# The last two chunks of a Mamba scan: output projection, layer norm and router written out by hand

## What was changed

The end of stage 1 is taken out of the general schedule. Chunk 31's late sums are added one by one, the first as soon as its parts are ready. Its four tiles of y are turned into four PSUM banks that the scan no longer uses; DVE adds u * D to each and gates the last two, POOL the first two; the projection goes tile by tile (k) over four banks, one for each block of 128 tokens. x of chunk 31 is loaded into a buffer of its own (x_end); sums and statistics go block by block. Variance and shift are computed on DVE, the power on POOL. ACT normalizes two blocks, DVE two. Router matmuls of chunk 30 come behind the projection, those of chunk 31 in halves behind their transposes, all into one bank, and one softmax handles both chunks. The scan and the steps of all earlier chunks are the same.

```diff
@@ -213,11 +213,17 @@
         lg = a.sb("lg", [P, NB, 8])
         mx = a.sb("mx", [P, NB])
         ssum = a.sb("ssum", [P, NB])
+        lg_end = a.sb("lg_end", [P, 2 * NB, 8])
+        mx_end = a.sb("mx_end", [P, 2 * NB])
+        ssum_end = a.sb("ssum_end", [P, 2 * NB])
+        x_end = xin[0][:].rearrange("p k t -> p (k t)").rearrange("p (b f) -> p b f", b=NB)
+        x1t_end = xin[1]
         da = [a.ps(f"da{i}", [P, CH]) for i in range(DA_RING)]
         ht = [a.ps(f"ht{i}", [P, 512]) for i in range(HT_RING)]
         spare = [a.ps(f"spare{i}", [P, 512]) for i in range(SPARE)]
 
         S = a.sem
...
         te_passed, dve_passed, sp_passed, pool_passed = S("te_passed"), S("dve_passed"), S("sp_passed"), S("pool_passed")
         win_in, loaded, ident_ok = S("input_weights_in"), S("weights_loaded"), S("ident_ready")
         relu_ok, last_summed = S("first_relu_ready"), S("last_pairs_added")
@@ -237,6 +243,15 @@
         xin_in, xres_in, b_out, b_in = (
             [S(f"xin_in{i}") for i in range(2)], S("xres_in"), S("b_out"), [S(f"b_in{i}") for i in range(2)])
         x1_out, x2_out = d["x1_out"], d["x2_out"]
...
+        y_bank = [da[0], da[1], da[2], ht[0]]
+        o_bank = [ht[1], ht[2], spare[0], spare[1]]
+        t_bank, l_bank = [da[1], da[2]], da[0]
 
         def step_done(kind, i, c):
 
@@ -347,8 +362,17 @@
                     chunk(c, c % 2, (FR, P1, P2), c < n_chunks - 3)
                 chunk(n_chunks - 2, 0, (FR, P1, P2), False)
                 chunk(n_chunks - 1, 1, (P1, P2), False)
-                chunk(n_chunks, 0, (P1, P2), False, False)
-                chunk(n_chunks + 1, 1, (P2,), False, False)
+                s, v = pe_done("Z", 3, n_chunks - 2)
+                sp.wait_ge(s, v)
+                sp.dma_start(x_end, rows(d["x"], n_chunks - 1)).then_inc(x_end_in, 16)
+                sp.wait_ge(normed, n_chunks - 1)
+                sp.dma_start(rows(d["x1s"], n_chunks - 2)[:, :, 0:256], xres[:]).then_inc(x1_out, 16)
+                sp.dma_start(rows(d["acc"], n_chunks - 2), xres[:]).then_inc(x2_out, 16)
+                sp.wait_ge(norm_act, 2)
+                sp.sem_inc(sp_passed, 1)
+                sp.wait_ge(norm_dve, 2)
+                sp.dma_start(rows(d["x1s"], n_chunks - 1)[:, :, 0:256], xres[:]).then_inc(x1_out, 16)
+                sp.dma_start(rows(d["acc"], n_chunks - 1), xres[:]).then_inc(x2_out, 16)
 
 
             @block.gpsimd
@@ -468,8 +492,13 @@
                     chunk(c, c % 4, (FR, P1, P2), True)
                 chunk(n_chunks - 2, 2, (FR, P1, P2), False)
                 chunk(n_chunks - 1, 3, (P1, P2), False)
-                chunk(n_chunks, 0, (P1, P2), False, False)
-                chunk(n_chunks + 1, 1, (P2,), False, False)
+                rstd_and_shift(n_chunks)
+                pool.wait_ge(silu_z, n_chunks)
+                for i in range(2):
+                    pool.wait_ge(y_done, i + 1)
+                    pool.tensor_tensor(g[:, i, :], g[:, i, :], sz[1][:, i, :], ALU.mult).then_inc(gated_pool, 1)
+                pool.wait_ge(stats_end, 3)
+                pool.tensor_tensor(rstd[:], ve[:], half[:], ALU.pow).then_inc(rstd_ok, 1)
 
 
             @block.scalar
@@ -648,8 +677,23 @@
                     chunk(c, c % 2, (FR, P1, P2))
                 chunk(n_chunks - 2, 0, (FR, P1, P2))
                 chunk(n_chunks - 1, 1, (P1, P2))
-                chunk(n_chunks, 0, (P1, P2), False)
-                chunk(n_chunks + 1, 1, (P2,), False)
+                for m, b in (x for slot in sorted(SCALE_AT) for x in SCALE_AT[slot] if x[0] >= slot[0]):
+                    scale_by_c(n_chunks - 1, 1, m, b)
+                for i in range(NB):
+                    other("norm", i, n_chunks, 0)
+                for i in range(2):
+                    evacuate("T", i, n_chunks, 1)
+                act.wait_ge(x1_out, 16 * (n_chunks - 1))
+                act.sem_inc(act_passed, 1)
+                act.wait_ge(x2_out, 16 * (n_chunks - 1))
+                act.wait_ge(stats_end, 4)
+                for b in range(2):
+                    act.activation(xres[:, b, :], x_end[:, b, :], ACT.Identity, bias=shift[:, b:b + 1],
+                                   scale=rstd[:, b:b + 1]).then_inc(norm_act, 1)
+                act.wait_ge(t_done, 1)
+                act.copy(x1t_end[:, 0, :], t_bank[0][:]).then_inc(x1t_act, 1)
+                act.wait_ge(sm_end, 2)
+                act.activation(lg_end[:], lg_end[:], ACT.Exp).then_inc(exp_end, 1)
 
 
             @block.tensor
@@ -754,7 +798,7 @@
                     def steps_of(c, here, ahead):
                         steps = [x for x in STEPS if (ahead if x[1] in AHEAD else GROUP[x[1]] in here)]
                         if c == n_chunks:
-                            steps = [(0, kind, i) for _, kind, i in sorted(steps, key=lambda x: GROUP[x[1]] != P2)]
+                            steps = [(0, kind, i) for _, kind, i in steps if kind == "T"]
                         return steps
 
                     todo = steps_of(c, groups, ahead)
@@ -809,8 +853,49 @@
                     chunk(c, c % 2, (FR, P1, P2), (FR, P1, P2), True)
                 chunk(n_chunks - 2, 0, (FR, P1, P2), (FR, P1, P2), False)
                 chunk(n_chunks - 1, 1, (P1, P2), (FR, P1, P2), False)
-                chunk(n_chunks, 0, (P1, P2), (P1, P2), False, False)
-                chunk(n_chunks + 1, 1, (P2,), (P1, P2), False, False)
+                chunk(n_chunks, 0, (P2,), (P1, P2), False, False)
+
+                def last_scores_of(tile, c):
+
+                    for b in c:
+                        for k in range(2):
+                            o = (2 * (b % 2) + k) * P
+                            last = te.matmul(l_bank[:, (b // 4 * 4 + b % 4) * 8:(b // 4 * 4 + b % 4) * 8 + 8],
+                                             tile[:, (b % 4) // 2, o:o + P], gate[:, k, :], start=k == 0, stop=k == 1)
+                    last.then_inc(l_done, 1)
+
+                te.wait_ge(last_summed, TILES - FIRST_LATE)
+                for i in range(DT):
+                    for b in range(NB):
+                        last = te.transpose(y_bank[i][:, b * P:(b + 1) * P], acc[1][:, b, i * P:(i + 1) * P], ident[:])
+                    last.then_inc(y_turned, 1)
+                s, v = step_done("T", 1, n_chunks)
+                te.wait_ge(s, v)
+                for k in range(DT):
+                    if k < 2:
+                        te.wait_ge(gated_pool, k + 1)
+                    else:
+                        te.wait_ge(gated_dve, k - 1)
+                    for b in range(NB):
+                        last = te.matmul(o_bank[b][:, 0:256], g[:, k, b * P:(b + 1) * P], wo[:, k, :],
+                                         start=k == 0, stop=k == DT - 1)
+                        if k == DT - 1:
+                            last.then_inc(o_done, 1)
+                last_scores_of(x1t, range(4))
+                for j in range(2):
+                    for b in range(2):
+                        if j == 0:
+                            te.wait_ge(norm_act, b + 1)
+                        else:
+                            te.wait_ge(norm_dve, b + 1)
+                        for k in range(2):
+                            last = te.transpose(t_bank[j][:, (2 * b + k) * P:(2 * b + k + 1) * P],
+                                                xres[:, 2 * j + b, k * P:(k + 1) * P], ident[:])
+                    last.then_inc(t_done, 1)
+                te.wait_ge(x1t_act, 1)
+                last_scores_of(x1t_end, range(4, 6))
+                te.wait_ge(x1t_dve, 1)
+                last_scores_of(x1t_end, range(6, 8))
 
 
             @block.vector
@@ -913,33 +998,92 @@
                         dve.reduce_sum(ssum[:], lg[:], AX.X).then_inc(sm, 1)
                         dve.wait_ge(sm, r * SM + 4)
                         dve.reciprocal(ssum[:], ssum[:]).then_inc(sm, 1)
-                        if c > n_chunks:
-                            dve.wait_ge(sm, r * SM + 5)
-                            dve.tensor_tensor(d["scores"][:, bass.ds(r * NB, NB), :], lg[:],
-                                              ssum[:].unsqueeze(2).to_broadcast([P, NB, 8]), ALU.mult).then_inc(sm, 1)
-
-                def last_sums(c, q):
-
-                    dve.wait_ge(scaled, (c + 1) * N_ACT)
-                    dve.wait_ge(mac_done, (c + 1) * N_DVE)
-                    dve.wait_ge(acc_in, 16 * (c * (TILES - 1) + FIRST_LATE - 1))
+
+                def last_outputs():
+
+                    c, q = n_chunks - 1, 1
+                    left = [x for slot in sorted(MAC_AT) for x in MAC_AT[slot] if x[0] >= slot[0]]
                     for t in range(FIRST_LATE, TILES):
-                        dve.wait_ge(last_summed, t - FIRST_LATE)
+                        for n, b in [x for x in left if tile_of(*x) <= t]:
+                            mac(c, q, n, b)
+                        left = [x for x in left if tile_of(*x) > t]
```

(101 more changed lines are left out.)

## What the kernel has to compute

```python
def _mamba_fwd(...):                     # d_inner 512, 16 states
    ...
    y = jnp.moveaxis(ys, 0, 1)           # sum over the states of h * C
    y = y + ut * D_param
    out_z = y * jax.nn.silu(z)
    return jnp.einsum('bld,ed->ble', out_z, out_proj_w)
...
x = _layernorm(x + _mamba_fwd(x, ...))
scores = _softmax(x @ gate_w.T)          # 8 experts
vals, idx = jax.lax.top_k(scores.T, k)   # needs the scores of all tokens
...                                      # experts add to x at idx
x = _layernorm(x + ffn(x))
```

## Where the time went without the edit

| | |
|---|---|
| median of 3 runs | 4378.42 us (4373.82 to 4379.44) |
| profiled execution | 4373.12 us, span 4371.4 us |
| busy | PE 3529.9, DVE 3735.5, ACT 3512.9, POOL 3497.5 us |
| mean granted TensorE clock | 0.935 |
| last scan ends | 3294.07 us after the span's start |
| last step of the last softmax ends | 3339.37 us |

### Profiler output for the unedited kernel

The page is one execution under the profiler, slowest core; times in us unless marked ns, Lnnn a source line. Parts: engine busy times, 40 slices in busy tenths (PEclk is TensorE's granted clock), DMA queues, the critical chain, the costliest instruction groups (busy, mean ns, idle before and its releaser), DMA issues. The chain is left out here.

```text
span 4371.4 us, 58022 instructions
## 1 busy us (share of the span) xinstructions
PE 3529.9 (81%) x19574; PEld 2466.5 (56%) x19574; DVE 3735.5 (85%) x4778; ACT 3512.9 (80%) x5984; POOL 3497.5 (80%) x1791
## 2 busy tenths in 40 slices
PE   7788888888888788888888878788765499999990
PEld 3455555555555555555555555555554388888880
DVE  5899999999999999999999999999995665666535
ACT  5899999999999999999999999999871365655646
POOL 3899999999899999999999999999892355555533
PEclk9999999999999999999999999999976699999995
DMA  3667777767666777777766677777662233333328
GB/s 89 152 160 174 167 168 166 173 161 172 155 164 163 177 169 171 170 168 165 176 162 169 155 164 167 179 167 174 157 145 40 72 63 62 64 63 63 62 31 311
DMA packets 184229, 626.30 MB, mean 143 GB/s; under 512 B 33904, under 2 KB 99568, under 8 KB 128640
## 3 DMA queue, kind: packets, MB, share of 16 engines
q0 software_dynamic: 74688, 366.52, 42.7%
q1 hardware_dynamic: 104640, 239.32, 16.4%
q10 hardware_dynamic: 4608, 16.78, 0.9%
HBM read 221.47 MB, written 68.68 MB: 66 GB/s over the span
## 5 line engine op out<-in xcount | busy, mean ns | idle before, releaser
L440 POOL TENSOR_TENSOR dbu<-du,bb 128x2048 f32<-128x2048 f32 x511 | 2436.0, 4819 | 101.0 <-DVE h L855 77.2
L855 DVE TENSOR_TENSOR_SCAN h<-da,hlast,dbu 128x512 f32<-128x512 f32 x1536 | 1868.0, 1265 | 82.2 <-POOL dbu L440 57.7
L748 PE MATMUL ht<-ident,h 128*128 128x128 f32 x8192 | 1176.5, 288 | 463.3 <-DVE h L855 179.5
L496 ACT ACTIVATE da<-dl,negA 128x512 f32<-128x512 f32 x2048 | 1413.9, 702 | 119.1 <-DVE h L855 114.1
L748 PEld LDWEIGHTS ht<-ident,h 128*128 128x128 f32 x8192 | 964.2, 147 | 880.9 <-DVE h L855 320.6
L515 ACT ACTIVATE pair<-ht,ct 128x512 f32<-128x512 f32 x896 | 592.2, 688 | 122.3 <-DMA acc<-pair 65.5
L855 DVE TENSOR_TENSOR_SCAN h<-da,dbu 128x512 f32<-128x512 f32 x512 | 592.4, 1204 | 44.5 <-POOL dbu L440 22.8
L672 PE MATMUL spare<-xin,win 128*128 128x512 f32 x1024 | 497.1, 615 | 10.8 <-DMA xin<-in_xt 7.7
L681 PE MATMUL spare<-xh,conv 128*128 128x512 f32 x1024 | 463.7, 595 | 0.8 <-ACT xh L527 0.8
L1416 ACT ACTIVATE hraw<-f,b 128x512 f32<-128x512 f32 x256 | 176.5, 689 | 261.1 <-PE f L1474 245.0
L1345 POOL DMA_INDIRECT sums<-ot,idx x128 | 204.7, 1599 | 212.0 <-DVE ot L1646 182.7
(11 more groups left out here) (185 smaller groups left out, 5594.6 us busy)
## 6 DMA issues: line engine op xcount, KB each, us to landing
acc<-pair POOLq DMA_DIRECT2D x222, 1024.0 KB, 7.4
bb<-b_rows SPq DMA_DIRECT2D x128, 1024.0 KB, 6.5
acc<-acc POOLq DMA_DIRECT2D x64, 1024.0 KB, 8.1
dl<-du POOLq DMA_DIRECT2D x62, 512.0 KB, 5.8
xin<-in_xt SPq DMA_DIRECT2D x32, 512.0 KB, 5.0
xres<-in_x SPq DMA_DIRECT2D x32, 512.0 KB, 3.9
x_scores<-xres SPq DMA_DIRECT2D x32, 512.0 KB, 4.6
sums<-xres SPq DMA_DIRECT2D x32, 512.0 KB, 6.4
```

What stands on the lines that cost most here:

```text
L440: pool.tensor_tensor(dbu[n % 2][:], du[q][:], bb[part % 2][:, m:m + 1, :].to_broadcast([P, DT, CH]), ALU.mult).then_inc(dbu_done, 1)
L496: act.activation(da[DA_SLOT[m]][:], dl[q][:, dt, :], ACT.Exp, scale=negA[:, dt, n:n + 1]).then_inc(exp_done, 1)
L748: last = te.transpose(ht[HT_SLOT[m]][:, dt * P:(dt + 1) * P], h[n % 2][:, dt, b * P:(b + 1) * P], ident[:])
L855: dve.tensor_tensor_scan(h[n % 2][:, dt, :], da[DA_SLOT[n * DT + dt]][:], dbu[n % 2][:, dt, :], start, ALU.mult, ALU.add).then_inc(scan_do ...
```

## Measured

New time over old: 0.9986, so close to no change.

| | before | after |
|---|---|---|
| median of 19 runs each | 4376.29 us | 4369.86 us |
| ratio after / before | | 0.9986 (95% interval 0.9980 to 0.9992) |
| profiled execution, span | 4371.4 us | 4372.8 us |
| end of the last scan to end of the last scores ("the tail") | 45.30 us | 35.26 us |
| end of the last scores to start of stage 3 | 79.80 us | 79.80 us |

The kernel is faster by 0.14%, about 6.1 us by this ratio (3.5 to 8.8; the two medians differ by 6.4), and the tail is shorter by 10.0 us. The two profiled executions don't show the gain in their spans, because the scan loop before the tail ended 9 us later in the second. Most of that is scatter: the eight kernels profiled in this study ended their last scan anywhere between 3294.1 and 3303.1 us, and five with the same scan code and the same early load between 3297.7 and 3303.1.

The account below looks back on a forecast made before the run. One serial chain between last scan and expert selection, each engine waiting for another, was taken as the bound. 7.4 + 1.0 + 3.1 + 0.5 = 12.0 us less gave 4366.4 us, range 4361 to 4374.

Parts of the forecast that it names:

- the 0.2% that was thought the likelier case: Whole kernel: faster by over 0.2%, chance 0.70; within 0.2% had 0.27 and slower 0.03.
- The transposes of y can start 4.1 us earlier: Tail, ahead of the projection: with own banks and chunk 30's router matmuls moved, transposes start at 3303.8, 4.1 us earlier.
- The projection starts 3.3 us sooner behind the transposes: Tail: the projection starts behind the last transpose, 3.7 us on instead of 7.06 us, 3.3 us more gained.
- Its length stays 8.70 us: Tail, projection: its length stays 8.70 us, so it ends 7.4 us earlier.
- a fear of half clock: Projection: runs wholly at half clock, some 5 us longer; with DVE as chain, about 4380 us; slower had chance 0.03.
- The other fear: Tail: DVE becomes the chain, giving back the other 7 us and 2 more; with half clock, about 4380 us.
- 1.0 us for statistics: Layer statistics after both sums, 1.40 us: block by block most hides under the projection, about 1.0 us gained.
- 0.5 us for the negated mean: Tail, after the projection: 0.5 us goes with the negated mean.
- 3.1 us from the normalization to the logits: Normalization to last router matmul: 9.4 us becomes an estimated 6.3 us with two engines, two banks and halves.
- softmax at no cost: End of the tail: the small softmax steps cost the same for both chunks.
- Every microsecond taken from the chain comes off the kernel: Last scan to expert selection: selection starts only behind the last router scores, so the 12.0 us sum comes off the kernel.
- nothing in the steady loop changes: Steady loop ahead of the tail: nothing in it changes.

## Looking back

### Why the forecast of the tail was nearly right and the time twice too hopeful

The forecast was 12.0 us less, at 4366.4 us; measured were about 6 us less, at 4369.86 us (ratio 0.9986, interval 0.9980 to 0.9992), inside the range of 4361 to 4374 us, but short of the 0.2% that was thought the likelier case. The 10.0 us of the tail came near 12.0 us in part by luck: 3.2 us were missing at its front, and 1.2 us came from a projection whose length the forecast had left alone. And the kernel before, run beside the changed one, had a median 2.1 us below the one that the forecast started from, so the forecast time is only 3.5 us off while the gain is 5.9 us off.

**Main cause.** The stretch between the last scan and the last router scores fell from 45.30 to 35.26 us, because three waits on its one serial chain went. Putting chunk 30's router matmuls back ahead of the transposes of y made the stretch 4.0 us longer. Letting the projection wait again for all four gatings made it 4.4 us longer. From the last normalization to the last router matmul, with two engines normalizing and halves overlapped, the trace shows 6.11 us instead of 9.42 us; which part of that the two engines and which the halves won wasn't tried. These three give more than 10.0 us, because another part of the change, the early sum on DVE, cost 3.4 us (next paragraph). Of these 10.0 us, 2.8 us were given back in the last stage and 1.1 us in the last chunk of the scan, which leaves 6.2 us.

**"The transposes of y can start 4.1 us earlier, at the time that chunk 30's own steps ended in the old trace": wrong, 0.9 us.** The step took the old end of chunk 30's steps as fixed. But the change also starts the first late sum earlier on DVE, and that falls on two tiny GpSimd operations of chunk 30's layer norm, which took 2.15 and 1.68 us instead of 0.23 and 0.20 us and ended within 0.1 us of the sum's end. The normalization came 3.4 us later, and with it the two transpose steps that stand ahead of y on TensorE. Held back to the old place, the sums ended 1.5 us later, the transposes of y started 4.3 us earlier than in the kernel before (forecast 4.1), and the tail was 3.4 us shorter, 31.87 us; the early sum put alone into the old kernel made its tail 4.5 us longer, 49.81 us. The slow operations end with the sum, as if waiting for it; a GpSimd operation that had begun 0.45 us ahead of a sum kept its 1.04 us. The page "SBUF — State Buffer" of the Trainium skill, section "Who interferes with whom", says that a DVE instruction with two SBUF inputs contends with a GpSimd instruction that reads SBUF. The trace agrees for these two: the sum reads two SBUF tiles, and they read small SBUF tiles (mean and variance; negated mean and power). The step also put the late start of the transposes down to shared PSUM banks. With banks of their own, but chunk 30's router matmuls ahead of them on TensorE, they started 17.3 us behind the last scan, so TensorE's order is enough to hold them.

**"The projection starts 3.3 us sooner behind the transposes": right, 3.6 us.** It started 3.48 us behind the first transpose, instead of 7.06 us.

**"Its length stays 8.70 us", with a fear of half clock: wrong on the good side.** It took 7.48 us. The granted clock was 0.97 from 0.4 to 5.4 us after its start, where it was 0.69 in its first 5 us before, and TensorE had been busy without a pause since the transposes (0.50 while they ran). With a pause of 2.9 us put back ahead of it, it took 8.9 us, at 0.63 in its first 4.3 us. Over the whole projection the clock was 0.96 instead of 0.82, and 7.48 x 0.96 = 7.2 us is nearly 8.70 x 0.82 = 7.1 us: nearly the whole difference is the clock. The other fear, that DVE would become the chain, didn't come true: it stood idle for 6.15 us ahead of y and for 3.21 us ahead of the block sums, waiting for TensorE both times.

**"About 1.0 us for statistics, 0.5 us for the negated mean, 3.1 us from the normalization to the logits, softmax at no cost": 0.6, 0.6, 3.3 and -0.2 us.** All near; together 4.3 us of the 4.6 us forecast. The new lengths in them were estimates, not rows of the old trace.

**"Every microsecond taken from the chain comes off the kernel" and "nothing in the steady loop changes": this is where the forecast lost most.** The selection of tokens (stage 2) followed the tail exactly (79.80 us in both), and the experts (stage 3) within half a microsecond, which is scatter: from the last scores to the last expert scatter passed 923.9 to 924.9 us in eight kernels. But ScalarE's program became three instructions shorter, 7073 instead of 7076. In the last stage the issue of its first store then took 2.85 us instead of 0.40 us, with one packet of program code fetched in that very stretch; in the kernel before, that packet had come 7.3 us ahead of the store. In all four kernels with this shorter program the issue took 2.85 to 3.72 us and ended 1.3 us behind the packet's end, so the wait for code is its likely cause; what is shown by experiment is the program's length. ScalarE's chain sets the end of that stage, which grew from 107.58 to 110.37 us. Three added semaphore increments on ScalarE, which nothing waits for, brought it back to 107.58 us. And the load of x for chunk 31, moved from behind the last scan to 42 us ahead of its end, made one state of that chunk 7.49 us instead of 6.42 us; loaded later, it was 6.42 us again. The visible step there is that TensorE ran 16 small router matmuls in 3.42 us at a granted clock of 0.50, instead of in 1.85 to 2.14 us; how the load brings that about stays open.

**The account.** 10.0 - 2.8 - 1.1 = 6.2 us (before rounding: 10.04 - 2.79 - 1.07), against 6.1 us measured (3.5 to 8.8). For the kernel with the sums held back it is 13.4 - 2.8 - 1.1 = 9.5 us, measured 10.1 us (4.8 to 14.9). With the three increments and the later load, both losses are gone and 10.4 us of tail are left, measured 8.8 us (4.8 to 12.7). The intervals are wide because the scan loop itself scatters by some microseconds from run to run. They fit the account, but they don't prove its small terms. Those rest on the stage times, one profile of each kernel: the 2.8 us on four kernels against four, the 1.1 us on five against three. Another state of that chunk also changed by 1.5 us between kernels without following the load, so the 1.1 us are the less certain of the two.

### What to carry to other kernels

When work on DVE is moved earlier, look at what GpSimd does in the slot that it moves into: a 2.3 us addition of two SBUF tiles stretched operations of 0.2 us eight- and ninefold here, and in a fixed order on TensorE that delay reaches everything queued behind it. Work that the chain doesn't need (another chunk's router matmuls) belongs behind the chain's matmuls, where it cost nothing here. And when a small change gives less than its stage shows, compare all other stages too: a program three instructions shorter moved a later stage by 2.8 us here, and this showed as a single long issue on ScalarE's queue with a code packet inside it.

### What was not expected of the hardware

- A first store issue of 2.85 us (2.85 to 3.72 us in four kernels) instead of 0.40 us, in code that was the same, with a code packet fetched during it. The packet began 1.2 to 2.1 us after the issue did, and the issue ended 1.3 us behind the packet in all four. In the new kernel the loads of that stage kept the DMA engines busy until about the packet's start; whether they delayed it wasn't tried.
- Two GpSimd operations on 128x4 values taking 2.15 and 1.68 us instead of 0.2 us beside a DVE addition of 2.29 us, to the same hundredth in the old kernel with the early sum and in the new one, while one of 1.04 us that had begun ahead of the addition kept its length.
- The 13th state of one chunk took either 6.42 us or 7.49 to 7.50 us in eight kernels, with nothing between, together with the length of sixteen small matmuls on TensorE (1.85 to 2.14 us, or 3.42 us).
